# K and V as one 2x2 block product of seven, in a linear attention and FFN layer on eight cores

## The diff under test

K and V of four heads become one block product. Two token tiles i and j by two halves of the contraction are the left operand; the two halves of the weight groups of K and V are the right one. Seven products of eight matmuls replace the four blocks of sixteen half-products, so a pair of tiles takes 56 matmuls where it took 64. The left sums S1 and S3 are made on GpSimd and S2 and S4 on VectorE; the four sums of the weights (T1 to T4) are made once per group on VectorE, T1 in place. The results are added up from PSUM and three float32 buffers E1, E2, E5, which ScalarE copies out; GpSimd adds the bias of K to E1.

The weights of a group stand in one of two sets of 32 KB, and the buffer QO goes: Q of the first four heads stays in SBUF, that of the other twelve is stored to memory and read back per head, and twelve heads of attention results are stored and read again before the projection. All sixteen slices of Wq have a place of their own. The last eight tiles of the tokens are normalised and transposed in the first four blocks of K and V, not during Q; the tokens of the FFN (x2T) are made in the last group, on GpSimd and ScalarE. In the FFN the banks BZ and BY are single, and the gate's SiLU runs block by block.

```diff
+            for n in range(NKV):                       # TensorE: 4 groups x 8 pairs of tiles
+                g, b = divmod(n, NPB)
+                i, j = 2 * b, 2 * b + 1
+                bx = pm[n % 2][:, :]
...
+                    E.wait_ge(sem["c21"], n - 1)
+                product(bx, lambda k: xa_lhs(i, 0, k), cols(w[0]), True, False, "p1")
+                if n:
+                    kv_i(n - 1)
+                    kv_p4(n - 1)
+                for a in pairs_in(g, b)[:1]:
+                    pair(a)
+                E.wait_ge(sem["s1"], n + 1)
+                E.wait_ge(sem["t1"], g + 1)
...
+                    E.wait_ge(sem["c12"], n)
+                product(BZ, s_of(0), cols(w[1]), True, False, "p5")
+                if n:
+                    kv_j(n - 1)
...
+                    E.wait_ge(sem["c11"], n)
+                product(BY, lambda k: xa_lhs(i, 1, k), cols(w[2]), True, True, "p2")
+                if n < 4:
+                    transposes(8 + 2 * n)
+                E.wait_ge(sem["s2"], n + 1)
+                E.wait_ge(sem["t2"], g + 1)
+                E.wait_ge(sem["ke1"], n + 1)
+                product(bx, s_of(1), cols(WT2), False, False, "p6")
...
+                product(BZ, s_of(3), cols(w[3]), False, True, "p3")
...
+                product(bx, s_of(2), cols(WT3), False, False, "p7")
+                if n < 4:
+                    transposes(9 + 2 * n)
...
+            for n in range(NKV):                       # VectorE
+                if n:
+                    c22(n - 1)
+                if late:
+                    scales(8 + 2 * n)
+                    scales(9 + 2 * n)
+                sub(sx(1), sx(0), xa(i, 0), "s2")
+                sub(sx(3), xa(i, 1), sx(1), "s4")
+                if early_max is not None:
+                    absmax(early_max)
+                if g and b == 0:
+                    t_three(g)
+                if n:
+                    c21(n - 1)
...
+                if g and b == 0:
+                    kv_out(g - 1)
+                    t_four(g)
+                for a in pairs_in(g, b)[:1]:
+                    pair(a)
+                if late and n < 3:
+                    stats(10 + 2 * n)
+                add(E1[:, :], BY, E1[:, :], "c11")
+                if late:
+                    trans_out(8 + 2 * n)
+                    if n < 3:
+                        stats(11 + 2 * n)
+                if late_max is not None:
+                    absmax(late_max)
+                if b == 6 and g < 3:
+                    t_one(g + 1)
+                add(v_view(Vxi), h_view(BZ), h_view(E2[:, :]), "c12")
+                for a in pairs_in(g, b)[1:]:
+                    pair(a)
+                if b == 7 and g < 3:
+                    t_two(g + 1)
...
+                E.tensor_tensor(out=sx(0), in0=xa(j, 0), in1=xa(j, 1), op=ALU.add)        # GpSimd, S1
+                E.tensor_tensor(out=sx(2), in0=xa(i, 0), in1=xa(j, 0), op=ALU.subtract)   # GpSimd, S3
+                E.tensor_tensor(out=E1[:, :], in0=E1[:, :], in1=bkB[g % 2][:, :], op=ALU.add)
...
+            E.wait_ge(sem["q_mm"], NU)                 # DMA queue of SyncE
+            for i in range(11, TT):
+                load_x(i)
```

More of the change, by code:

```diff
@@ L22 @@
 TT = 16
-NDT = 4
+NG = 4
+NPB = 8
+NKV = NG * NPB
+NB = 8
 NU = 32
 NXF = 4
-NWQ = 8
 NQ0 = 6
@@ L77, in build_program @@
[L77 to L90, removed]
+        xf = [at(f"xf{i}", (128, D), F32, B_O + 8 * K1 * i if i < 3 else WM_O) for i in range(NXF)]
@@ new lines, in build_program @@
+        xn = [at(f"xn{i}", (128, D), BF16, B_O + (24 + 4 * i) * K1) for i in range(2)]
+        wq_home = [A_O + 4 * K1 * i for i in range(8)] + [T_O + 4 * K1 * i for i in range(6)] + [
+            WM_O, WM_O + 4 * K1]
+        WQ = [at(f"WQ{i}", (128, D), BF16, wq_home[i]) for i in range(KC)]
+        QST = [at(f"QST{i}", (128, TOWN), BF16, S_O + 2 * K1 * i) for i in range(4)]
+        QR = [at(f"QR{i}", (128, TOWN), BF16, QR_O + 2 * K1 * i) for i in range(4)]
+        WR = [[at(f"WR{s}{j}", (128, 8 * 512), BF16, (A_O, B_O)[s] + 8 * K1 * j) for j in range(4)]
+              for s in range(2)]
@@ new lines, in build_program @@
+        WT4, WT2, WT3 = (at(f"WT{n}", (128, 8 * 512), BF16, T_O + 8 * K1 * j) for j, n in enumerate((4, 2, 3)))
+        SX = [at(f"SX{i}", (128, 8 * 128), BF16, S_O + 2 * K1 * i) for i in range(4)]
+        WM = at("WM", (128, D), F32, WM_O)
+        R12B = at("R12B", (128, TOWN), F32, WM_O)
+        x2tmp = at("x2tmp", (128, TOWN), F32, WM_O + 4 * K1)
+        x2T = at("x2T", (128, KC * TOWN), BF16, A_O)
+        SG = [at(f"SG{i}", (128, D), BF16, B_O + 4 * K1 * i) for i in range(2)]
+        gT = at("gT", (128, KC * TOWN), BF16, B_O + 8 * K1)
@@ new lines, in build_program @@
+        WS = [at("WS0", (128, D), F32, WM_O), at("WS1", (128, D), F32, T_O + 8 * K1)]
+        xres = [at(f"xres{i}", (128, TOWN), F32, A_O + 4 * K1 * i) for i in range(4)]
+        outF = [at(f"outF{i}", (128, TOWN), F32, A_O + 16 * K1 + 4 * K1 * i) for i in range(3)]
+        OH = [at(f"OH{h}", (128, TOWN), BF16, (T_O + 16 * K1 if h < 4 else S_O) + 2 * K1 * (h % 4))
+              for h in range(8)]
+        WOf = [at(f"WOf{do}", (128, D), BF16, o) for do, o in
+               ((2, WM_O), (3, WM_O + 4 * K1), (4, T_O + 8 * K1), (5, T_O + 12 * K1))]
@@ new lines, in build_program, with pairs_in, gate_done @@
+        PAIRS = {1: (0,), 2: (1,), 3: (2,), 4: (3, 4), 5: (5,), 6: (6,), 7: (7,)}
+        def pairs_in(g, b):
+            return [8 * (g - 1) + p for p in PAIRS[b]] if g and b else []
+        MAXES = {(0, 4): (None, 0), (0, 5): (1, 2), (0, 6): (3, 4), (0, 7): (5, None)}
+        MAXES.update({(1, b): (None, 6 + i) for i, b in enumerate((1, 2, 3, 5, 6))})
+        MAXES.update({(2, b): (None, 11 + i) for i, b in enumerate((1, 2, 3, 5, 6))})
+        def gate_done(n):
+            return ("g11", "g12", "g21", "g22")[n % 4], n // 4 + 1
@@ L223, in sync_prog @@
             load_x(0)
             E.dma_start(out=cst[:, :], in_=ap["consts"][:, :]).then_inc(sem["c_in"], 16)
[L225 to L228, removed]
+            for i in range(1, 8):
                 load_x(i)
             E.dma_start(out=epsd[:, :], in_=ap["pos_r"].to_broadcast([128, TOWN])).then_inc(sem["pos_in"], 16)
-            E.dma_start(out=bkB[:, :], in_=ap["bk_r"][0:1, 0:512].to_broadcast([128, 512])).then_inc(sem["bk_in"], 16)
@@ L249, in sync_prog @@
[L249 to L252, removed]
+            load_bk(0)
+            load_bk(1)
+            load_bv(0)
+            for dq in range(4, KC):
+                spill(dq)
+                if dq in (10, 12, 14):
+                    load_x(8 + (dq - 10) // 2)
+            E.wait_ge(sem["q_mm"], NU)
+            for i in range(11, TT):
+                load_x(i)
@@ new lines, in sync_prog @@
+            for i in range(6):
+                load_max(i)
+            for g in (1, 2):
+                m = 5 * g + 1
+                load_max(m)
+                load_bk(g + 1)
+                load_bv(g)
+                load_max(m + 1)
+                swap_head(4 * g - 4)
+                load_max(m + 2)
+                load_max(m + 3)
+                swap_head(4 * g - 3)
+                swap_head(4 * g - 2)
+                load_max(m + 4)
+                swap_head(4 * g - 1)
+            load_bv(3)
@@ L253, in sync_prog @@
+            for h in range(8, 11):
+                swap_head(h)
+            E.wait_ge(sem["x2"], KC)
+            load_ws(0, 0)
+            E.wait_ge(sem["p6"], NKV)
+            load_ws(1, 0)
+            swap_head(11)
+            E.wait_ge(sem["p7"], NKV)
+            for i in range(4):
+                E.wait_ge(sem[f"od{i}_out"], 48)
             for b in range(1, NB):
                 E.wait_ge(sem["sg2"], b)
-                E.dma_start(out=WS[1][:, :], in_=ap["ws"][(2 * b + 1) * 128:(2 * b + 2) * 128, :]
-                            ).then_inc(sem["ws1_in"], 16)
+                load_ws(1, b)
@@ L257, in sync_prog @@
                 E.wait_ge(sem["sg1"], b)
-                E.dma_start(out=WS[0][:, :], in_=ap["ws"][2 * b * 128:(2 * b + 1) * 128, :]
-                            ).then_inc(sem["ws0_in"], 16)
+                load_ws(0, b)
+                if b == 1:
+                    E.wait_ge(sem["p4"], NKV)
+                if b <= 6:
+                    for h in (2 * b - 2, 2 * b - 1):
+                        E.dma_start(out=o_head(h), in_=ap["od"][h * 128:(h + 1) * 128, :]).then_inc(sem["qo_in"], 16)
@@ L279, in pool_prog, with load_w @@
         def pool_prog(E):
[L280 to L292, removed]
+            def load_w(g, j):
+                w, c0 = ap[("wk", "wv")[j % 2]], 4096 * (j // 2)
+                for c in range(2):
+                    E.dma_start(out=WR[g % 2][j][:, c * 2048:(c + 1) * 2048],
+                                in_=w[g * 128:(g + 1) * 128, c0 + c * 2048:c0 + (c + 1) * 2048]
+                                ).then_inc(sem[f"wr{g % 2}{j}_in"], 16)
```

(205 more changed lines are left out.)

696 lines of the change are left out of this document (366 added, 330 removed).

## The program it belongs to

```python
x = _layernorm(x)                                   # D = 2048
Q = relu(x @ Wq.T + bq) * decay                     # 16 heads of 128
K = relu(x @ Wk.T + bk) * decay
V = x @ Wv.T + bv
KV   = einsum('bhnd,bhne->bhde', K, V)
Ksum = K.sum(axis=2)
out  = (Q @ KV) / (Q @ Ksum + 1e-6)
s = out.reshape(b, n, 2048) @ Wo.T + bo
y = (_layernorm(x) * lnw + lnb) @ sign(W).T * max(abs(W)) * gamma + beta
x_out = x_in + s * silu(y)
```

## The kernel as it stood

| | us |
|---|---|
| median of 3 runs (lowest to highest) | 858.76 (856.85 to 861.15) |
| profiled execution, its own time | 860.71 |
| its span, slowest core (all cores) | 859.1 (852.7 to 859.1) |
| TensorE matmul busy | 817.7 (95%) |
| VectorE busy | 420.4 (49%) |
| ScalarE busy | 233.0 (27%) |
| GpSimd busy | 38.7 (4%) |

### Its profile

The page is one execution under the profiler, slowest core; times in us unless marked ns, Lnnn a source line. Parts: engine busy times, 40 slices in busy tenths (PEclk is TensorE's granted clock), DMA queues, the critical chain, the costliest instruction groups (busy, mean ns, idle before and its releaser), DMA issues.

```text
span 859.1 us, 11111 instructions; the slowest of 8 cores (852.7 to 859.1 us)
## 1 busy us (share of the span) xinstructions
PE 817.7 (95%) x4115; PEld 385.9 (45%) x4115; DVE 420.4 (49%) x495; ACT 233.0 (27%) x296; POOL 38.7 (4%) x73
## 2 busy tenths in 40 slices
PE   1689999999999999999999999999998999999997
PEld 1344444444444444444444444444443444444443
DVE  4621344021680467364665436452847877444443
ACT  3643555222111121111121111221233445470000
POOL 1001100000100000000000000000010000300000
PEclk9989999999999999999999999999999999999999
DMA  8998997000510832814626426011058452999541
GB/s 243 253 142 180 246 236 128 1 1 0 87 25 1 134 124 65 181 50 103 167 85 118 122 80 111 1 31 69 1 134 209 148 196 98 182 246 235 183 158 74
DMA packets 26068, 104.13 MB, mean 121 GB/s; under 512 B 2464, under 2 KB 6688, under 8 KB 19872
## 3 DMA queue, kind: packets, MB, share of 16 engines
q0 software_dynamic: 13056, 33.56, 25.7%
q1 hardware_dynamic: 12960, 69.86, 24.4%
HBM read 128.57 MB, written 8.39 MB: 159 GB/s over the span
## 4 chain that ended last, share of the span: by engine, by line
PE 90%; DMA 5%; DVE 2%; ACT 1%; issue 1%; SPq 0%; DVEq 0%; ACTq 0%; POOLq 0%
PE pm L802 26%; PE pm L783 26%; PE pm L893 13%; PE pm L717 10%; PE pm L814 9%; DMA xf<-x 3%; DMA WQ<-wq 2%; PE kvp L753 2%; PE kvp L814 2%; PE pt L700 1%; DVE m_bst L481 1%; PE pt L734 1%; PE pt L738 1%; ACT xn L352 0%; DVE m_dd L509 0%
## 5 line engine op out<-in xcount | busy, mean ns | idle before, releaser
L802 PE MATMUL pm<-WV,XT 128*128 128x512 bf16 x1024 | 230.7, 379 | 0.0
L783 PE MATMUL pm<-WK,XT 128*128 128x512 bf16 x1024 | 223.8, 379 | 0.0
L783 PEld LDWEIGHTS pm<-WK,XT 128*128 128x128 bf16 x1024 | 100.0, 98 | 119.9
L802 PEld LDWEIGHTS pm<-WV,XT 128*128 128x128 bf16 x1024 | 98.4, 98 | 110.5
L717 PE MATMUL pm<-XT,WQ 128*128 128x512 bf16 x512 | 117.1, 389 | 5.3 <-DMA WQ<-wq 3.0
L509 DVE RECIPROCAL m_dd<-m_dd 128x512 f32<-128x512 f32 x32 | 107.3, 3352 | 3.3
L431 ACT ACTIVATE KS<-m_Kt,m_decf 128x512 bf16<-128x512 f32 x64 | 46.0, 722 | 194.9 <-DVE m_Kt L607 194.9
L893 PE MATMUL pm<-QO,XT 128*128 128x512 bf16 x448 | 97.0, 379 | 0.0
L607 DVE TENSOR_TENSOR m_Kt<-pm,m_bkB 128x512 f32<-128x512 f32 x64 | 43.8, 688 | 100.8 <-PE pm L783 100.5
L438 ACT CAST m_Vx<-pm 128x512 bf16<-128x512 f32 x64 | 37.7, 588 | 189.2 <-PE pm L802 185.8
L717 PEld LDWEIGHTS pm<-XT,WQ 128*128 128x128 bf16 x512 | 50.4, 100 | 66.7 <-issue 11.9
(11 more groups left out here) (90 smaller groups left out, 484.8 us busy)
## 6 DMA issues: line engine op xcount, KB each, us to landing
xf<-x SPq DMA_DIRECT2D x16, 1024.0 KB, 11.8
WM<-ws SPq DMA_DIRECT2D x16, 1024.0 KB, 5.1
WS<-ws SPq DMA_DIRECT2D x16, 1024.0 KB, 5.5
WQ<-wq POOLq DMA_DIRECT2D x16, 512.0 KB, 17.2
WK<-wk POOLq DMA_DIRECT2D x16, 512.0 KB, 15.9
WV<-wv POOLq DMA_DIRECT2D x16, 512.0 KB, 12.9
xres<-xT SPq DMA_DIRECT2D x16, 512.0 KB, 10.3
yT<-outF SPq DMA_DIRECT2D x16, 512.0 KB, 3.4
```

The costliest lines, as they stand in the source:

```text
L783: m = E.matmul(out=pm[u % 4][:, :], lhsT=XT[:, kc * SEQ + tc * 128:kc * SEQ + (tc + 1) * 128], rhs=WK[:, kc * 512:(kc + 1) * 512], start=( ...
L802: m = E.matmul(out=pm[u % 4][:, :], lhsT=XT[:, kc * SEQ + tc * 128:kc * SEQ + (tc + 1) * 128], rhs=WV[:, kc * 512:(kc + 1) * 512], start=( ...
```

## A guess before measuring

The prediction took TensorE to bound the K and V stage, with VectorE's added work fitting beside it. It summed 858.8 - 56.8 + 17 to about 819 us, range 802 to 848, with a 0.84 chance of faster.

## On the chip

New time over old: 1.0462, so slower.

| | before, us | after, us |
|---|---|---|
| median of the runs (lowest to highest) | 858.44 (856.85 to 861.15) | 898.58 (897.02 to 899.79) |
| profiled execution, its own time | 860.71 | 898.05 |
| its span, slowest core | 859.1 | 896.5 |
| TensorE matmul busy | 817.7 | 783.0 |
| VectorE busy | 420.4 | 552.8 |

The change makes the kernel slower: ratio 1.0462, 95% interval 1.044 to 1.0485. TensorE does 34.7 us less, and the span is 37.4 us longer. Some executions of any of these kernels run some per cent longer, with a lower clock on one die (the kernel before once took 965.91 us); they are left out of the figures.

The account below looks back on a forecast made before the run.

Parts of the forecast that it names:

- 17 us given back: Whole kernel: 2 to 3 us at each of three group starts, 5 us in the first blocks, 5 us of small waits.
- The step on TensorE's saving: K and V stage: 1,792 matmuls instead of 2,048 at about 0.222 us each, so 56.8 us go from TensorE's path.
- 5 us in the first blocks: First K and V blocks: 5 us lost, as the last tokens load only after Q and are normalised between products.
- 2 to 3 us: Start of each of three groups: 2 to 3 us lost, where two weight sums stand ahead of or beside an add.
- 5 us of small waits: Busiest groups of K and V: small waits of TensorE for results in a fixed order, 5 us in all.
- some 94 us of a group's 108: K and V, per group of eight: VectorE's work of about 94 us fits beside some 108 us of TensorE.
- the way to the other side: K and V: slow GpSimd two-input sums make VectorE bound all 32 blocks, 2 us more each, about 883 us; chance of slower 0.12.
- Q and the projection stay as they are: Q and projection stages: no change in time, the eight late transposes only move.
- What was taken for granted of the FFN: FFN stage: no term for a change; its 101.53 of 105 us TensorE busy was cited to show seven products pipeline well.
- Storing and reading back Q and the attention results: Trips of Q and the attention results through memory: they run beside the work and cost nothing.

## Review

### Why the prediction was wrong

It said 819 us, faster, by 56.8 us of matmuls saved and 17 us given back. Measured were 898.58 us, a ratio of 1.0462 (1.044 to 1.0485).

The step on TensorE's saving held. The products take about the time forecast (0.2157 us each when nothing waits, where the forecast had 0.222, so 55.2 us saved and not 56.8). When VectorE and GpSimd were given far less to do, with every product kept ("thin queues" below: six of the sixteen maxima and seven eighths of GpSimd's sums and of the reciprocals left out, and K's bias add moved forward), the K and V stage took 434.6 us against 472.9 before, and the whole 0.965 of the time before.

The step that failed is the sum of what is given back: "5 us in the first blocks", "2 to 3 us" at the start of each of three groups, "5 us of small waits", 17 us together. The K and V stage alone gave back 81.5 us, and the FFN's stage, for which the forecast had no term, 17 more. The forecast set VectorE's load, some 94 us of a group's 108 (its terms add up to 92), against TensorE's time and called it a fit. But TensorE now needs results of the block before at fixed places, and VectorE, ScalarE and GpSimd make them in queues that also hold other work. Load did not decide: with the reciprocals cut to an eighth, VectorE did 65 us less in the stage and the stage lost only 9 us.

So the main cause of the slower time is waiting: TensorE stood still 62 us in the K and V stage for results of other engines, nearly all of it for two that were queued behind other work on VectorE and its partners (43.1 us before the K-V product of a pair's second tile, 15.3 before product 4, the one of the seven that runs in the next block), and ran some 17 us longer in its matmuls because its clock fell after such waits (441.5 us busy, against 424.3 with thin queues). Together that is 79 of the 81.5 us. It is shown by thinning the queues all at once: the two waits fell to 9.3 us together, and 69 us came back.

Block by block, beside the run with thin queues, the terms look like this. The first blocks, with 5 us in the forecast, took 15.3 to 15.4 us each in both, where a block in which nothing waits takes 13.0 to 13.1 and the late tiles' own matmuls 1.8 more: this term was not too small. The three group starts, with 6 to 9 us in the forecast, took 14.4 us more. Most was lost where the forecast had 5 us of small waits: 22.7 us in the three blocks of the first group where most of the maxima stand, 11.1 in the three blocks with two pairs, and some 20 spread over the others.

No single item carries it. The six maxima of the first group, each behind its own 1 MB load into one buffer, cost about 14 us (left out: ratio 1.0298, with a lowered clock on some cores; 19 us in the one run without that); the forecast counted their 2.28 us of work and not the wait for the load, up to 6.0 us long. The trace of the kernel before had 10.2 us of idle time ahead of the maxima for these loads, but there TensorE stood still only 3.0 us in the whole stage. Moving K's bias add ahead of the maxima and of a weight sum gained only about 10 us (1.0345), because the wait then caught the next result. GpSimd's sums cost about 16 us (cut to an eighth: 1.0279); the forecast had named them only as the way to the other side, at 883 us, by VectorE becoming the bound; VectorE's sums did get slower, from 0.69 to 1.49 and 1.31 us, and the bound did not come. The reciprocals, where two pairs stand in one block above all, cost 10 to 12 us (cut to an eighth: 886.7 and 888.9 us). GpSimd's sums for the FFN's tokens, with the ScalarE work that follows each of them, stand in the last group (between its first block and its last 13.5 to 19.5 us each, 13.0 to 15.9 with thin queues); these were changed only together with the rest, so their share is not measured by itself. These four changes, taken singly, gave some 50 us, the first two partly the same waits; the rest of the 69 us belongs to that last item or comes back only when the others are gone too, and the runs don't part the two.

The step "Q and the projection stay as they are" held: the projection took 115.6 us in both. Q's stage became 13.3 us shorter, for the late transposes that left it and cost 7 us in K and V.

What was taken for granted of the FFN did not hold: its stage went from 106.2 to 123.5 us, 11.7 us more standing still and 5.6 us more in matmuls, about 2 of them the last products of K and V, which now run there. Read from the trace, three waits at its start make up most of the standing: 2.2 us for the last add of V, behind two of the FFN's sums on VectorE; 3.0 us for sums of a weight slice whose sign stood on ScalarE behind the ReLU of the last K tile (the slice itself had landed some 5 us earlier); and 5.7 us for a ScalarE copy behind the sign of the next slice, which was issued 9.9 us into the stage, where the kernel before had issued it 13.8 us ahead. Putting that copy ahead of the late slice changed nothing (1.0468): a wait of 3.0 us for sums came up instead. The stage also kept 123.0 us when the K and V queues were thin. A kernel with an earlier load was not tried, so what the late load costs stays open.

Storing and reading back Q and the attention results showed in no wait of TensorE of note, as forecast. But they were not taken out in any run.

### What to carry to other kernels

When a change makes the busiest engine's work shorter by handing work to engines that had been idle, don't compare their load with its time: list, for each result it waits for, everything that stands ahead of it in the maker's queue, and for each of those what that waits for, loads above all. Moving one item forward often moves the wait to the next; the test is to thin all the queues at once and see whether the saving appears, knowing that this shows where the time went and not that a full kernel can have it. And look at what the new buffers displace: a load that used to be issued ahead of its stage (here by 13.8 us) may now be issued inside it (9.9 us in).

### What the runs showed of the hardware

**TensorE's clock fell after a wait.** Right behind a wait of 9.19 us in the first group eight matmuls took 3.62 us at a granted clock of 0.50 (1.2 GHz), and two products later 1.89 us at 1.00 (2.4 GHz). In the stretch with the longest waits the mean clock was 0.86, the third number from the end of this row:

```profile
212.10:309.00 96.90, 75.08 (x329) 33.05 (x334) 52.62 (x49) 15.82 (x26) 37.65 (x26) 0.86 0.54 125
```

The mean of the K and V stage was 0.96 and went to 1.00 when most of the waits went. So the waits cost more than their length: 62 us of them came with some 17 us of slower matmuls.

**VectorE and GpSimd took turns on two-input sums in SBUF.** Here are GpSimd and then VectorE at one block near the end of the third group:

```profile
525.29 3.24 POOL L430 TENSOR_TENSOR SX<-XT 128x1024 bf16<-128x1024 bf16 x1 [5.65 <-PE pm L1050]
528.50 1.71 POOL L435 TENSOR_TENSOR m_E<-m_E,m_bkB 128x512 f32<-128x512 f32 x1
```

```profile
524.27 2.28 DVE L731 TENSOR_TENSOR WT<-WR,WR 128x4096 bf16<-128x4096 bf16 x1
526.47 0.16 DVE L933 TENSOR_REDUCE m_maxg<-m_maxg 128x1 f32<-128x16 f32 x1
526.55 0.68 DVE L728 TENSOR_TENSOR m_Vxj<-pm,m_E 128x512 bf16<-128x512 f32 x1
527.15 1.93 DVE L731 TENSOR_TENSOR SX<-SX,XT 128x1024 bf16<-128x1024 bf16 x1
```

GpSimd's sum takes 2.12 us when it goes first (at 547.15 us, for one); here it was issued at 525.29, during VectorE's weight sum, which ended at 526.55, and it ended at 528.53, some 2 us later. VectorE's sum, 0.69 us alone, was issued at 527.15 and ended at 529.08, some 0.6 us after that. VectorE's add of a PSUM bank in between took its usual 0.68 us. So in this example each ended only after the other's whole instruction, and the add that takes one operand from PSUM was not held. The Trainium skill, in "SBUF — State Buffer", section "Who interferes with whom", states that a VectorE instruction with two SBUF inputs contends with a GpSimd instruction that reads SBUF, and that one with at most one such input, outside VectorE's two-port modes, does not; the trace agrees (1.93 us against 0.69, and 0.68 us for the add from PSUM).

**GpSimd is three times slower here.** A two-input bf16 sum of 128x1024 took 2.12 us undisturbed against VectorE's 0.69.
